# Twelve-part decoder on eight cores: a state-space convolution in fewer, wider matmuls, one quarter of it moved into layer 3, and roundings placed ahead of layer 3's maxima

## The chip, the cores and the metric

One Trainium2 chip, eight cores in two dies of four. Each core computes one of the eight sequences of the batch with the same program; no core waits for another. The metric is device time in microseconds of the slowest core. A core has a matmul engine (PE, with its weight loads as PEld), VectorE (DVE), ScalarE (ACT), GpSimd (POOL) and SyncE (SP), which here only issues transfers. Each engine runs its own list in order and meets the others at semaphores.

## The reference

A decoder of four layers with three parts each (self-attention, a part with the context, a feed-forward), each as x = x + part(layernorm(x)), on x of 8 x 128 x 256. The parts that matter here:

- Layer 2's second part reads the context by plain attention; its feed-forward is a mixture of experts (low-rank corrections of a shared matrix chosen by two of eight experts).
- Layer 3's attention has 16 query heads and 4 key heads; the query's input is h times sigmoid(sum of |h|) per token. Its feed-forward uses weights rounded to -1, 0 and 1: round(w / mean|w|), clipped.
- Layer 3's second part is a long convolution. It depends on x only at its end:

```python
kv = jnp.einsum('bhil,bhjl->bijhl', k_, v_)          # both from the context
y = jnp.fft.irfft(kv_f * kernel_f, n=fft_size)[..., :L]
out = y + kv * D[None, None, None, :, None]
out = jnp.einsum('bijhl,bhil->bjhl', out, q_)        # q_ = layernorm(x)
```

## The kernel before

Everything stays in the core's memory; tiles are 128 partitions (token or feature) by columns. Eight accumulation banks of 128 x 512 words serve every matmul. The order of each engine's work is written out by hand in one function an engine (`tensor_program`, `scalar_program`, `vector_program`, `gpsimd_program`, `sync_program`), and `inc` and `at` name the semaphore counts. On PE, `take(b, ...)` hands out bank b and waits until the reader named at its last take is done with it. `warm(bk, n)` issues n filler matmuls of 128 x 512 bf16 whose result nobody reads; the tables `FILL`, `FILL_MAXIMA`, `FILL_EXP` and `FILL_DOWN` hold how many stand at each place.

**A part** runs so: DVE takes mean and variance of the new x from a bank (`norm`, L1105 to L1109), POOL raises the variance to the power -1/2 (L1588), DVE writes h (L1113), PE transposes h (`features`, L287), ACT copies it out (`hT_copy`, L892), PE projects.

**A softmax** (`softmax_values`) runs so: scores lie in banks 0 to 3 one way round and in 4 to 7 the other way; DVE takes the row maxima of banks 0 to 3 (`maxima`, L1208), PE transposes the maxima (L501), ACT and DVE split them in two parts (L917, L1144, `max_lo`), PE subtracts them with 16 matmuls of 128 columns (nm by pick), ACT takes the exponentials (L957), PE multiplies by the values (E by tables), DVE divides (`normalise`, L1215), and `down` projects back.

**The convolution** (`conv(g)`, four heads of the sixteen in each g) multiplies a 128 x 256 table a head (`toep`, in tile mxraw) by the products of the context (`kv`, also mxraw, made by POOL at L1641). The 128 positions are two halves: the low half of the output needs one product, the high half two. `conv_diagonal` (DVE L1444) first adds D to the table's diagonal, one instruction a head, and all four `conv` wait for all sixteen. `y_copy` on ACT (L982) brings each result out. Before, conv(0) stands ahead of layer 2's context part, conv(1) in it, conv(2) and conv(3) after it, all in `l2x`. `l3x` multiplies y by q (`l3x_products`, L1580: DVE the first half of the columns, POOL the second) and DVE sums (L1455).

**The roundings** of layer 3's feed-forward weights are `ternary(n)`, three DVE instructions of 128 x 1536 each (L1473 to L1477). **The routing** of the experts spreads one-hot rows with eight f32 matmuls (weights `moe_c`, moving `ohT`; seen as w by tables).

## Time and profile before

| | us |
|---|---|
| three runs without a profile | 277.77, 265.07, 277.58 |
| their median | 277.58 |
| the profiled execution's own time | 266.41 |
| its span on the slowest core, core 4 | 264.6 |
| spans of the eight cores | 259.0 to 264.6 |

The span runs from the first to the last instruction of a core; the 1.8 us between 264.6 and 266.41 lie around it. PE is busy for 86% of the span, DVE 60%, ACT 25%, POOL 24%. The page of the profile shows in 40 slices how busy each engine is and which share of full speed the granted PE clock had; a stretch of the timeline shows in order of time what each engine did, what it waited for before, and for how long. A row such as "164.78 2.79 PE ... x24" starts at 164.78 us, lasts 2.79 us and merges 24 records; an f32 matmul leaves two records, a bf16 matmul one. The chain that ended last counts PE for 53% of the span and DVE for 21%.

### The profile page before, as it was taken

Reading aid. Unit: us, or ns where it says so; the run is one execution under the profiler, and the core shown is the slowest. Engines: PE = TensorE matmul, PEld = TensorE weight load, DVE = VectorE, ACT = ScalarE, POOL = GpSimd, SP = SyncE. Lnnn points to the kernel's source line nnn. Section 1 sums busy time; section 2 is a strip of 40 time slices with the busy share of each in tenths; the row PEclk is TensorE's granted clock in tenths of the full one; section 3 lists DMA queues with packets and bytes.
Section 4 is the critical chain, followed back from the end, with each engine's and each line's share of the span. In section 5 each row is a group of like instructions: output and inputs, shape, how many; then the busy total and the mean of one; then the engine's idle time right before and its main releaser. Section 6 shows DMA issues by size and latency. Waiting matters only on the chain.

```text
span 264.6 us, 4542 instructions; the slowest of 8 cores (259.0 to 264.6 us)
## 1 busy us (share of the span) xinstructions
PE 227.0 (86%) x1923; PEld 168.9 (64%) x1923; DVE 158.2 (60%) x334; ACT 65.6 (25%) x144; POOL 63.8 (24%) x63
## 2 busy tenths in 40 slices
PE   6988999999999978566627979999999999598785
PEld 4863746779766666232213957899999967374374
DVE  2568679665548698965696468222654631944812
ACT  2151515140305224112500132202323011121040
POOL 5010004464311372364332400000035000001500
PEclk9799659999999999896898999999999999869999
DMA  5979999897700004900000000600000000000000
GB/s 112 263 198 331 332 335 348 244 311 313 302 17 2 0 2 97 358 5 0 0 1 2 0 2 0 240 0 2 0 2 1 0 2 0 2 0 0 0 2 20
DMA packets 7738, 25.46 MB, mean 96 GB/s; under 512 B 1811, under 2 KB 5139, under 8 KB 6309
## 3 DMA queue, kind: packets, MB, share of 16 engines
q1 hardware_dynamic: 7718, 25.18, 30.0%
q8 instruction: 15, 0.25, 0.4%
q14 instruction: 5, 0.04, 0.1%
HBM read 25.04 MB, written 0.13 MB: 95 GB/s over the span
## 4 chain that ended last, share of the span: by engine, by line
PE 53%; DVE 21%; issue 14%; POOL 6%; ACT 2%; DMA 2%; SPq 0%; POOLq 0%; DVEq 0%; ACTq 0%
PE bank L266 51%; DVE ng L1208 3%; POOL mxw L1593 2%; DVE ng L1168 2%; DMA w<-in_w 2%; POOL E L1580 2%; POOL mxq L1595 1%; DVE h L1113 1%; DVE mxw L1323 1%; DVE mxw L1320 1%; DVE mxw L1318 1%; POOL rstd L1588 1%; DVE mxb L1292 1%; ACT hT L892 1%; DVE mxs L1259 1%
## 5 line engine op out<-in xcount | busy, mean ns | idle before, releaser
L266 PE MATMUL bank<-identb 128*128 128x512 bf16 x182 | 50.5, 416 | 0.5 <-DVE ng L1208 0.4
L1593 POOL TENSOR_TENSOR mxw<-mxw 128x512 f32<-128x512 f32 x13 | 22.2, 1706 | 68.0 <-DVE mxw L1323 63.8
L266 PEld LDWEIGHTS bank<-identb 128*128 128x128 bf16 x182 | 17.8, 106 | 20.1 <-issue 5.5
L1588 POOL TENSOR_TENSOR rstd<-ve,mhalf 128x1 f32<-128x1 f32 x12 | 6.6, 551 | 93.1 <-DVE ve L1109 93.1
L266 PE MATMUL bank<-hT,w 128*128 128x128 f32 x172 | 22.3, 291 | 3.0 <-ACT hT L892 1.8
L266 PEld LDWEIGHTS bank<-hT,w 128*128 128x128 f32 x172 | 21.2, 204 | 4.3 <-issue 2.4
L266 PE MATMUL bank<-nm,pick 128*128 128x128 f32 (+1 forms) x96 | 16.7, 325 | 3.8 <-DVE nm L1144 3.6
L892 ACT COPY hT<-bank 128x128 f32<-128x128 f32 x22 | 4.8, 269 | 57.7 <-PE bank L287 57.7
L266 PEld LDWEIGHTS bank<-nm,pick 128*128 128x128 f32 x96 | 14.1, 223 | 6.9 <-DVE nm L1144 5.3
L1208 DVE TENSOR_REDUCE ng<-bank 128x4 f32<-128x512 f32 x16 | 9.9, 683 | 10.3 <-PE bank L266 10.3
L1595 POOL TENSOR_TENSOR mxq<-mxw 128x512 bf16<-128x512 f32 x12 | 15.6, 1296 | 0.9
L266 PE MATMUL bank<-w1x,w2f 128*128 128x128 f32 x112 | 12.7, 275 | 0.0
L266 PEld LDWEIGHTS bank<-w1x,w2f 128*128 128x128 f32 x112 | 12.6, 192 | 0.0
L1168 DVE TENSOR_REDUCE ng<-bank 128x2 f32<-128x512 f32 x16 | 9.9, 682 | 3.4 <-PE bank L266 3.4
L266 PEld LDWEIGHTS bank<-mxraw 128*128 128x128 f32 x96 | 11.1, 192 | 0.1
L266 PE MATMUL bank<-mxraw 128*128 128x64 f32 x96 | 11.0, 273 | 0.0
L1653 POOL TENSOR_TENSOR E<-E,w1x 128x512 f32<-128x512 f32 (+1 forms) x4 | 4.5, 1133 | 23.5 <-ACT E L990 23.5
L951 ACT ACTIVATE w2f<-bank 128x512 f32<-128x512 f32 x16 | 8.4, 614 | 6.7 <-PE bank L266 6.7
L1113 DVE TENSOR_SCALAR h<-bank,mv,rstd 128x256 f32<-128x256 f32 x8 | 4.4, 544 | 9.5 <-POOL rstd L1588 9.5
L957 ACT ACTIVATE E<-bank 128x512 f32<-128x512 f32 x16 | 8.6, 601 | 5.2 <-PE bank L266 5.2
L677 PE MATMUL bank<-identb,mxq 128*128 128x128 bf16 x48 | 4.4, 227 | 6.4 <-POOL mxq L1595 6.4
L1215 DVE RECIPROCAL o<-bank 128x128 f32<-128x128 f32 x8 | 7.6, 948 | 3.5 <-PE bank L266 3.5
(257 smaller groups left out, 419.6 us busy)
## 6 DMA issues: line engine op xcount, KB each, us to landing
w2f<-in_w2f SPq DMA_DIRECT2D x1, 4104.0 KB, 19.3
mxraw<-in_mx SPq DMA_DIRECT2D x3, 1024.0 KB, 21.1
w0f<-in_w0f SPq DMA_DIRECT2D x3, 1024.0 KB, 15.9
w<-in_t SPq DMA_DIRECT2D x3, 768.0 KB, 7.2
w<-in_w SPq DMA_DIRECT2D x1, 2048.0 KB, 27.5
w0f<-in_w2f SPq DMA_DIRECT2D x1, 2048.0 KB, 7.1
mxraw<-in_ssm SPq DMA_DIRECT2D x1, 2048.0 KB, 10.7
w<-in_w SPq DMA_DIRECT2D x4, 256.0 KB, 4.8
```

The costliest lines, as they stand in the source:

```text
L266: return e.matmul(out, lhsT, rhs, start=start, stop=stop, skip_group_check=True)
L892: e.copy(hT[:, c, :], psum[4 * c][:, 0:128]).then_inc(*inc("hT", L, c))
L951: e.activation(E0[:, u % 2, hd:hd + 2, :], psum[EXPB[u][r]][:, :].rearrange("p (c t) -> p c t", c=2), ACT.Exp, scale=8 ** -0.5).then_inc(* ...
L957: e.activation(E[:, r * 512:r * 512 + 512], psum[4 + r][:, :], ACT.Exp, scale=0.25).then_inc(*inc("exp", L, r))
L1113: e.tensor_scalar(h[:, :], src, mv[:, 0:1], rstd[:, :], ALU.subtract, ALU.mult).then_inc(*inc("norm", L))
L1168: e.tensor_reduce(ng[:, o_:o_ + 2], psum[MAXB[g][r]][:, :].rearrange("p (c s) -> p c s", c=2), AX, ALU.max, negate=True).then_inc(*inc("ne ...
L1208: e.tensor_reduce(ng[:, 4 * r:4 * r + 4], psum[r][:, :].rearrange("p (c w) -> p c w", c=4), AX, ALU.max, negate=True).then_inc(*inc("negma ...
L1215: e.reciprocal(o[:, a * 128:a * 128 + 128], psum[1 + a][:, 128:256]).then_inc(*inc("rec", L, a))
L1580: e.tensor_tensor(pd[:, s, :, :], y5[:, c, s, :, :], qv[:, s, :].unsqueeze(2).broadcast_to([128, 8, 8, 8]), ALU.mult).then_inc(*inc("pq", ...
L1588: e.tensor_tensor(rstd[:, :], ve[:, :], mhalf[:, :], ALU.pow).then_inc(*inc("rstd", L))
L1593: e.tensor_tensor(u, u, c, ALU.add).then_inc(*inc("mxp", *key))
L1595: e.tensor_tensor(dst, u, c, ALU.subtract).then_inc(*inc("mxo", *key))
```

## The change

1. **Convolution.** A head takes two matmuls: the table's first 128 columns against both halves of kv at once (128 columns out), then its second 128 against the first half (64 columns, added to the high half). Before it was three of 64 columns.
2. **Its place.** conv(3) leaves `l2x`; its two halves stand in layer 3's `softmax_values` where fillers stood, one before and one behind the transpose of the maxima, in bank 1. `y_copy(3)` moves on ACT to between layer 3's `max_hi` and its exponentials.
3. **Diagonal.** Six of the sixteen instructions go ahead of `l2_rope`, ten stay behind `max_lo`.
4. **Routing.** Six of the eight spreading matmuls become bf16 (`moe_b` by `ohTb`), with one more small load and one more small ACT copy.
5. **Roundings.** `ternary(1)` and `ternary(2)` go ahead of layer 3's `maxima`.
6. **Fillers.** Layer 3's head 7 to 1, with its first three mask matmuls moved ahead of the transposes; its second 4 to 0; `FILL_EXP` (2 before each of the four products with the values) goes.
7. **Products of y and q**: all four on DVE.

The diff, without the table of constants (the spreading weights split into a bf16 and an f32 table):

```diff
@@ -130,7 +130,8 @@
 
         pick = sb("pick", 16, FR)
         tables = sb("tables", 4096)
-        row, moe_c, alibi = tables[64:65, 0:ROWS], tables[96:112, 0:1024], tables[0:2, 2048:2944]
+        row, moe_c, alibi = tables[64:65, 0:ROWS], tables[96:112, 0:256], tables[0:2, 2048:2944]
+        moe_b = tables[96:112, 256:640].bitcast(BF)
         assert ROWS <= 4096
         iota = sb("iota", 8)
         smT = sb("smT", 2)
@@ -220,7 +221,7 @@
         gqT, hqT = cut(E[:, 1024:1536].bitcast(BF), 8), cut(E[:, 1536:1664].bitcast(BF), 2)
         x2 = sb("x2", 568)
         rt = sb("rt", 112)
-        ohT = w0[96:112, 1920:2176]
+        ohTb, ohTw = w0[96:112, 1920:1984].bitcast(BF), w0[96:112, 2048:2176]
         tc3 = sb("tc3", 12)
 
         mk = MK[:, :].rearrange("p (k c t) -> p k c t", k=3, c=2)
@@ -237,6 +238,7 @@
 
         QBANK = [(0, slice(0, 256)), (1, slice(0, 256)), (7, slice(0, 256)), (7, slice(256, 512))]
 
+        CONVB = (7, 6, 7, 1)
         MAXB = [(0, 1, 2, 3), (4, 5, 6, 0), (1, 2, 3, 7), (1, 2, 7, 1)]
         EXPB = [(5, 6, 0, 4), (5, 6, 0, 4), (1, 7, 5, 6), (0, 4, 2, 1)]
         TURNB = (4, 2)
@@ -253,9 +255,8 @@
         BEFORE = {L: p for p, L in zip(STAGES, STAGES[1:])}
         AFTER = {p: L for p, L in zip(STAGES, STAGES[1:])}
 
-        FILL = {"L0x": 4, "L0F": 8, "L1": 7, "L1x": 10, "L2": 7, "L2x": 1, "L2F": 1, "L3": 7, "L3q": 4, "L3x": 7, "L3F": 8}
+        FILL = {"L0x": 4, "L0F": 8, "L1": 7, "L1x": 10, "L2": 7, "L2x": 1, "L2F": 1, "L3": 1, "L3q": 0, "L3x": 7, "L3F": 8}
         FILL_MAXIMA = {"L0x": 4, "L1": 5, "L1x": 4, "L2": 4, "L3": 5}
-        FILL_EXP = 2
         FILL_DOWN = {"L1": 7, "L1x": 8, "L2": 7, "L3": 7, "L3x": 16}
 
 
@@ -494,13 +495,18 @@
 
             def softmax_values(L):
                 bk = take(0, "maxlo", L)
-                warm(bk, FILL_MAXIMA[L])
+                if L == "L3":
+                    conv(3, (0, 1))
+                else:
+                    warm(bk, FILL_MAXIMA[L])
                 if L == "L1x":
                     mx_weight(6)
                 w.wait_ge(*at("negmax", L, 3))
                 e.transpose(bk[0:16, 0:128], ng[:, 0:16], ident[:, :]).then_inc(*inc("maxT", L))
                 result = ("oT", L, 0)
-                if L != "L1x":
+                if L == "L3":
+                    conv(3, (2, 3))
+                elif L != "L1x":
                     warm(take(1, *result), 2)
                 w.wait_ge(*at("maxlo", L))
                 for r in range(4):
@@ -509,9 +515,8 @@
                         i = mm(psum[4 + r][:, c * 128:c * 128 + 128], pick[:, j:j + 1].broadcast_to([128, 128]), nm[:, 0:128],
                                stop=c == 3)
                     i.then_inc(*inc("cols", L, r))
-                if L == "L1x":
+                if L in ("L1x", "L3"):
                     take(1, *result)
-                warm(psum[1], FILL_EXP)
                 w.wait_ge(*at("v", L))
                 slots = vslotx if L == "L1x" else vslot
                 w.wait_ge(*at("ones16"))
@@ -632,11 +637,11 @@
                 for c in range(4):
                     mm(bq[:, c * 128:c * 128 + 128], alibi[:, c * 128:c * 128 + 128], alibi[:, 640:768], start=c == 0)
                 mm(bk[:, 0:128], alibi[:, 512:640], alibi[:, 768:896], start=True)
+                seed("L3", range(5, 8))
                 features("L3")
                 w.wait_ge(*at("load", "w3"))
                 project(bk, lambda dc, c: l3k[:, dc, :], hT, False, 1, "L3").then_inc(*inc("kz", "L3"))
                 values("L3", take(3, "v", "L3"), l3v, hT, 64)
-                seed("L3", range(5, 8))
                 features("L3q", h, ("gated3",))
                 project(bq, lambda dc, c: l3q[:, dc, c * 128:c * 128 + 128], hT, False, L="L3q").then_inc(*inc("qz", "L3"))
                 seed("L3", (4, 0, 2, 3, 1))
@@ -730,7 +735,6 @@
                 w.wait_ge(*at("x2c"))
                 mm(bk[:, 0:256], x2[:, 256:384], ctok[:, :], True, True).then_inc(*inc("x2o"))
                 conv(2)
-                conv(3)
 
 
             def l2f():
@@ -773,10 +777,10 @@
                 for k in range(3):
                     for c in range(2):
                         out = (bm[:, (2 * k + c) * 128:(2 * k + c) * 128 + 128] if k < 2 else br[:, c * 128:c * 128 + 128])
-                        i = mm(out, moe_c[:, (2 * k + c) * 128:(2 * k + c) * 128 + 128], ohT[:, 0:128],
-                               start=c == 0 and k % 2 == 0, stop=True)
+                        i = mm(out, moe_b[:, (2 * k + c) * 128:(2 * k + c) * 128 + 128],
+                               ohTb, start=c == 0 and k % 2 == 0, stop=True)
                 for k in range(2):
-                    i = mm(br[:, 256 + k * 128:384 + k * 128], moe_c[:, 768 + k * 128:896 + k * 128], ohT[:, 128:256],
+                    i = mm(br[:, 256 + k * 128:384 + k * 128], moe_c[:, k * 128:k * 128 + 128], ohTw,
                            stop=True)
                 i.then_inc(*inc("mkz"))
                 for n in range(2):
@@ -813,17 +817,16 @@
                 i.then_inc(*inc("down", "L2F"))
 
 
-            def conv(g):
-                bk = take(7 - g % 2, "y", g)
+            def conv(g, heads=range(4)):
+                bk = take(CONVB[g], "y", g) if heads[0] == 0 else psum[CONVB[g]]
                 w.wait_ge(*at("kv"))
                 w.wait_ge(*at("dT"))
-                for k in range(4):
+                for k in heads:
                     hd = 4 * g + k
-                    lo, hi = bk[:, k * 128:k * 128 + 64], bk[:, k * 128 + 64:k * 128 + 128]
-                    mm(lo, toep[:, hd, 0:128], kv[:, 0, hd, :], start=k == 0)
-                    mm(hi, toep[:, hd, 128:256], kv[:, 0, hd, :])
-                    i = mm(hi, toep[:, hd, 0:128], kv[:, 1, hd, :], stop=True)
-                i.then_inc(*inc("conv", g))
+                    mm(cut(bk[:, k * 128:k * 128 + 128], 2), toep[:, hd, 0:128], kv[:, :, hd, :], start=k == 0)
+                    i = mm(bk[:, k * 128 + 64:k * 128 + 128], toep[:, hd, 128:256], kv[:, 0, hd, :], stop=True)
+                if heads[-1] == 3:
+                    i.then_inc(*inc("conv", g))
 
             def l3x():
                 features("L3x")
@@ -979,7 +982,7 @@
 
             def y_copy(g):
                 w.wait_ge(*at("conv", g))
-                e.copy(y[:, g * 512:g * 512 + 512], psum[7 - g % 2][:, :]).then_inc(*inc("y", g))
+                e.copy(y[:, g * 512:g * 512 + 512], psum[CONVB[g]][:, :]).then_inc(*inc("y", g))
 
             def attend(L):
                 max_hi(L)
@@ -1064,12 +1067,12 @@
             e.copy(x2[:, 256:384], psum[2][:, 0:128]).then_inc(*inc("x2c"))
             y_copy(1)
             hT_copy("L2F")
-            for g in range(2, 4):
-                y_copy(g)
+            y_copy(2)
             w.wait_ge(*at("rtd"))
             e.activation(rt[:, 65:66], rt[:, 64:65], ACT.Exp).then_inc(*inc("rte"))
             w.wait_ge(*at("ohTz"))
-            e.copy(ohT, psum[0][0:16, 0:256]).then_inc(*inc("ohT"))
+            e.copy(ohTb, psum[0][0:16, 0:128]).then_inc(*inc("ohT"))
+            e.copy(ohTw, psum[0][0:16, 128:256]).then_inc(*inc("ohT"))
             w.wait_ge(*at("mkz"))
             e.copy(MK[:, 0:512], psum[1][:, :]).then_inc(*inc("MK", 0))
             e.copy(MK[:, 512:768], psum[3][:, 0:256]).then_inc(*inc("MK", 2))
@@ -1089,7 +1092,9 @@
             w.wait_ge(*at("vz", "L3"))
             hT_copy("L3q")
             q_copy("L3", 1)
-            attend("L3")
+            max_hi("L3")
+            y_copy(3)
+            exps("L3")
             hT_copy("L3x")
             x_copy("L3")
             hT_copy("L3F")
@@ -1438,9 +1443,9 @@
                 w.wait_ge(*at("feat", "L3", 1))
                 e.tensor_scalar(h[:, :], h[:, :], q8s[:, 11:12], None, ALU.mult).then_inc(*inc("gated3"))
 
-            def conv_diagonal():
+            def conv_diagonal(heads):
                 w.wait_ge(*at("load", "toep"))
-                for hd in range(H):
+                for hd in heads:
                     e.scalar_tensor_tensor(out=toep[:, hd, 0:128], in0=x2[:, 0:128], scalar=x2[:, 520 + hd:521 + hd],
                                            in1=toep[:, hd, 0:128], op0=ALU.mult, op1=ALU.add).then_inc(*inc("dT"))
 
@@ -1449,8 +1454,7 @@
                 w.wait_ge(*at("y", 3))
                 for c in range(2):
                     pd = E[:, c * 1024:c * 1024 + 1024].rearrange("p (h j i) -> p h j i", h=H, j=8)
-                    if c == 0:
-                        l3x_products(e, c)
+                    l3x_products(e, c)
                     w.wait_ge(*at("pq", c, 1))
                     e.tensor_reduce(o[:, c * 128:c * 128 + 128].rearrange("p (h j) -> p h j", h=H), pd, AX, ALU.add
                                     ).then_inc(*inc("pd"))
@@ -1538,10 +1542,11 @@
             mx_out(gq[:, 512:1024], 2, 16, ("i", 1))
             l2x()
             norm_sum("L2")
+            conv_diagonal(range(6))
             l2_rope()
             maxima("L2")
             max_lo("L2")
-            conv_diagonal()
+            conv_diagonal(range(6, H))
             normalise("L2")
             norm_sum("L2x")
             l2x_scores()
@@ -1551,10 +1556,10 @@
             w.wait_ge(*at("norm", "L3"))
             l3_gate()
             k_copy("L3", 2, 128)
+            ternary(1)
+            ternary(2)
             maxima("L3")
-            ternary(1)
             max_lo("L3")
-            ternary(2)
             normalise("L3")
             norm_sum("L3x")
             l3x()
@@ -1578,7 +1583,7 @@
             for half in range(2):
                 s = slice(8 * half, 8 * half + 8)
                 e.tensor_tensor(pd[:, s, :, :], y5[:, c, s, :, :], qv[:, s, :].unsqueeze(2).broadcast_to([128, 8, 8, 8]),
-                                ALU.mult).then_inc(*inc("pq", c, half, sem=("vec_step", "pool_moe")[c]))
+                                ALU.mult).then_inc(*inc("pq", c, half))
 
 
         def gpsimd_program(e, w):
@@ -1658,9 +1663,6 @@
             e.tensor_tensor(gated[:, 0:FH * 128], X[0][:, 0:FH * 128], X[1][:, 0:FH * 128], ALU.add).then_inc(*inc("zf"))
             rstd_of("L3")
             rstd_of("L3x")
-            w.wait_ge(*at("hT", "L3x", 1))
-            w.wait_ge(*at("y", 3))
-            l3x_products(e, 1)
             rstd_of("L3F")
 
 
@@ -1699,6 +1701,7 @@
             load(x2[:, 520:536], IN["l3D"].partition_broadcast(128), "toep")
             load(x2[:, 0:128], IN["c_anti"], "toep")
             load(moe_c, IN["c_moe"], "moe_c")
+            load(moe_b, IN["c_moeb"].bitcast(BF), "moe_c")
             load(iota[:, :], IN["c_iota"], "moe_c")
             load(alibi, IN["c_alibi"], "alibi")
             w.wait_ge(*at("pv0", 3))
```

PE around conv(0), from layer 2's back projection (w,oT) to the scores with the context (ctxT,hT); mxraw rows are the convolution, identb rows with 512 columns fillers. Before:

```order
L266 MATMUL bank<-w,oT 128x256 x2
L266 MATMUL bank<-mxraw 128x64 x12
L266 MATMUL bank<-identb 128x512
L287 MATMUL bank<-ident,h 128x128 x2
L266 MATMUL bank<-ctxT,hT 128x128 x2
```

And now:

```order
L267 MATMUL bank<-w,oT 128x256 x2
L267 MATMUL bank<-mxraw 128x128
L267 MATMUL bank<-mxraw 128x64
L267 MATMUL bank<-mxraw 128x128
L267 MATMUL bank<-mxraw 128x64
L267 MATMUL bank<-mxraw 128x128
L267 MATMUL bank<-mxraw 128x64
L267 MATMUL bank<-mxraw 128x128
L267 MATMUL bank<-mxraw 128x64
L267 MATMUL bank<-identb 128x512
L288 MATMUL bank<-ident,h 128x128 x2
L267 MATMUL bank<-ctxT,hT 128x128 x2
```

Twelve matmuls became eight in the same place, with the transposes of h behind them.

DVE in layer 3, from the gated h to the split of the maxima; the rows of 128x1536 are the roundings, the row of 128x4 x4 the maxima. Before:

```order
L1439 TENSOR_SCALAR h<-h,q8s 128x256
L1203 COPY kT<-bank 128x128
L1208 TENSOR_REDUCE ng<-bank 128x4 x4
L1473 TENSOR_SCALAR w<-w,tc 128x1536
L1475 TENSOR_SCALAR w<-w 128x1536
L1477 TENSOR_SCALAR w<-w 128x1536
L1144 TENSOR_TENSOR nm<-bank,nm 16x128
```

And now:

```order
L1444 TENSOR_SCALAR h<-h,q8s 128x256
L1208 COPY kT<-bank 128x128
L1477 TENSOR_SCALAR w<-w,tc 128x1536
L1479 TENSOR_SCALAR w<-w 128x1536
L1481 TENSOR_SCALAR w<-w 128x1536
L1477 TENSOR_SCALAR w<-w,tc 128x1536
L1479 TENSOR_SCALAR w<-w 128x1536
L1481 TENSOR_SCALAR w<-w 128x1536
L1213 TENSOR_REDUCE ng<-bank 128x4 x4
L1149 TENSOR_TENSOR nm<-bank,nm 16x128
```

Nothing stands between the maxima and their split any more; both roundings stand ahead of the maxima.

PE in layer 3's softmax, from the second half of the scores (qT,kT) to the product with the values (E,tables). Before:

```order
L266 MATMUL bank<-qT,kT 128x128 x16
L266 MATMUL bank<-identb 128x512 x5
L501 MATMUL bank<-ident,ng 16x128
L266 MATMUL bank<-identb 128x512 x2
L266 MATMUL bank<-nm,pick 128x128 x16
L266 MATMUL bank<-identb 128x512 x2
L266 MATMUL bank<-E,tables 32x128 x32
```

And now:

```order
L267 MATMUL bank<-qT,kT 128x128 x16
L267 MATMUL bank<-mxraw 128x128
L267 MATMUL bank<-mxraw 128x64
L267 MATMUL bank<-mxraw 128x128
L267 MATMUL bank<-mxraw 128x64
L505 MATMUL bank<-ident,ng 16x128
L267 MATMUL bank<-mxraw 128x128
L267 MATMUL bank<-mxraw 128x64
L267 MATMUL bank<-mxraw 128x128
L267 MATMUL bank<-mxraw 128x64
L267 MATMUL bank<-nm,pick 128x128 x16
L267 MATMUL bank<-E,tables 32x128 x32
```

The convolution stands where five and two fillers stood, and the last two fillers are gone.

## Rows read from the trace of the kernel before

**Rows 1.** The page: granted PE clock in 40 slices of the span, in tenths.
```profile
PEclk9799659999999999896898999999999999869999
```

**Rows 2.** Timeline of PE, layer 2 to routing: start, us, what [idle before <-releaser].
```profile
164.78 2.79 PE L266 MATMUL bank<-mxraw 128*128 128x64 f32 x24
...
167.62 0.38 PE L287 MATMUL bank<-ident,h 128*128 128x128 f32 x2
...
168.79 2.79 PE L266 MATMUL bank<-mxraw 128*128 128x64 f32 x24
171.42 0.28 PE L728 MATMUL bank<-ident,x 128*128 128x128 f32 x1
...
172.65 5.47 PE L266 MATMUL bank<-mxraw 128*128 128x64 f32 x48
...
178.17 0.38 PE L287 MATMUL bank<-ident,h 128*128 128x128 f32 x2
```

**Rows 3.** Timeline of DVE, the same stretch.
```profile
157.52 4.29 DVE L1444 SCALAR_TENSOR_TENSOR mxraw<-x,mxraw 128x128 f32<-128x128 f32 x16
...
166.48 0.55 DVE L1113 TENSOR_SCALAR h<-bank,mv,rstd 128x256 f32<-128x256 f32 x1 [0.66 <-POOL rstd L1588]
...
174.93 0.41 DVE L1113 TENSOR_SCALAR h<-x,mv,rstd 128x256 f32<-128x256 f32 x1 [0.67 <-POOL rstd L1588]
```

**Rows 4.** Timeline of ACT: the exponential of layer 2's context part.
```profile
169.83 0.40 ACT L1061 ACTIVATE x<-x 128x128 f32<-128x128 f32 x1 [0.70 <-DVE x L1367]
```

**Rows 5.** Timeline of DVE: the end of layer 1's softmax.
```profile
86.90 0.29 DVE L1217 TENSOR_TENSOR oT<-bank,o 128x128 f32<-128x128 f32 x1
```

**Rows 6.** Timeline of PE in the experts: spreading, and 28 matmuls of 128 columns.
```profile
185.09 2.05 PE L266 MATMUL bank<-w,tables 16*128 16x128 f32 x16
...
202.49 6.50 PE L266 MATMUL bank<-mxT,w0f 128*128 128x128 f32 x56
```

**Rows 7.** Timeline of PE in the attentions of layer 2 and layer 3.
```profile
157.54 2.00 PE L266 MATMUL bank<-nm,pick 128*128 128x128 f32 x16 [0.23 <-DVE nm L1144]
...
159.92 1.95 PE L266 MATMUL bank<-E,tables 128*32 128x128 f32 x64
...
214.55 1.68 PE L266 MATMUL bank<-identb 128*128 128x512 bf16 x7
...
219.23 0.38 PE L287 MATMUL bank<-ident,h 128*128 128x128 f32 x2
...
229.93 3.68 PE L266 MATMUL bank<-nm,pick 128*128 128x128 f32 x16 [2.52 <-DVE nm L1144]
...
234.42 3.00 PE L266 MATMUL bank<-E,tables 128*32 128x128 f32 x64
```

**Rows 8.** Timeline of DVE in layer 3's attention.
```profile
217.33 0.35 DVE L1439 TENSOR_SCALAR h<-h,q8s 128x256 f32<-128x256 f32 x1
...
224.16 2.48 DVE L1208 TENSOR_REDUCE ng<-bank 128x4 f32<-128x512 f32 x4 [6.28 <-PE bank L266]
226.56 1.01 DVE L1473 TENSOR_SCALAR w<-w,tc 128x1536 f32<-128x1536 f32 x1
...
229.59 0.28 DVE L1144 TENSOR_TENSOR nm<-bank,nm 16x128 fp32r<-16x128 f32 x1
```

**Rows 9.** Windows of 3 us: busy time of each engine, granted clock (PEclk), DMA.
```profile
99.00:102.00 3.00, 1.81 (x16) 1.33 (x15) 2.31 (x5) 1.05 (x3) 2.19 (x2) 1.00 0.00 0
...
231.00:234.00 3.00, 3.00 (x15) 2.58 (x14) 1.88 (x2) 2.15 (x4) 0.00 (x0) 0.50 0.00 0
```

**Rows 10.** Timeline of DVE, a sum of two tiles while POOL rests.
```profile
139.81 0.69 DVE L1281 TENSOR_TENSOR mxw<-mxw 128x512 f32<-128x512 f32 x1
```

**Rows 11.** Timeline of DVE and POOL: products of y and q, and their sums.
```profile
244.12 3.22 DVE L1580 TENSOR_TENSOR E<-w0f,hT 128x512 f32<-128x512 f32 x2 [0.89 <-ACT hT L892]
247.38 2.52 DVE L1455 TENSOR_REDUCE o<-E 128x128 f32<-128x1024 f32 x2
...
244.17 4.48 POOL L1580 TENSOR_TENSOR E<-w0f,hT 128x512 f32<-128x512 f32 x2 [1.51 <-ACT hT L892]
```

9 lines of the change are left out of this document (5 added, 4 removed).

## The prediction

> **What bounds the kernel now.** I read the page first, then the chain of waits, then the timeline of each engine from layer 2 on, where the change lies. The page gives a span of 264.6 us on the slowest core, and a granted PE clock that is near full but for a few dips [rows 1]. The last dip (the 6 near the end) lies in layer 3's softmax, so the reader should go there. A first pass over the stretch shows three kinds of limit. From layer 2's attention to the end of the experts PE works nearly without a gap: after conv(2) and conv(3) the transposes start at 178.17, though h was ready at 174.93 + 0.41 = 175.34 [rows 2, 3]. In layer 3's softmax PE waits 2.52 us for the split of the maxima, which stands on DVE behind a rounding [rows 7, 8]. At the very end DVE and POOL multiply y by q beside one another, each slowly [rows 11].
>
> **The change part by part.** All times are of core 4's profiled execution.
>
> *Convolution.* 24 records of 64 columns take 2.79 us and 48 take 5.47, so 0.114 to 0.116 us a record; 56 records of 128 columns take 6.50, 0.116 a record [rows 2, 6]. A record costs the same at either width, so what counts is how many there are: 16 in place of 24 for four heads, 1.85 us in place of 2.79. The Trainium skill, TensorE: Matmul & The Clock Gate, section "Back-to-back issue gap", lets a matmul's cost go with its columns, which would make three of 64 cost as much as one of 128 and one of 64, and the convolution's own saving nil; the same page's section on LDWEIGHTS gives about P/1.2 ns for P weight columns, an estimate of 107 ns for 128. The trace agrees with the second, for its 64-column records are no shorter than its 128-column ones.
>
> *conv(0).* It starts at 164.78 and holds PE until the one filler and the transposes at 167.62, while h is ready at 166.48 + 0.55 = 167.03 [rows 2, 3]. Now PE is free near 166.9 and h ends the wait: transposes at 167.08, gain 0.55.
>
> *conv(1).* The transpose of the exponentials waits behind it until 171.42; they are ready at 169.83 + 0.40 plus the sum's readout of 0.1, so about 170.3 in the old times, and 169.8 once the chain ahead is 0.55 earlier [rows 2, 4]. conv(1) now starts at 168.24 and frees PE at about 170.0: further gain 0.9.
>
> *conv(2) and conv(3).* 5.47 us become 1.85, and the transposes then wait for h, 175.34 against 178.17 less the start of 0.1: gain 2.8. conv(3)'s rest of 3.62 is more than that, and 0.7 us of PE idle is left there.
>
> *Diagonal.* Sixteen take 4.29 us and end at 161.81, right before the divisions [rows 3]; ten end 1.6 us sooner. That alone gains nothing, since PE reaches the back projection over its own fillers, but it lets the next item count. The six that go ahead of the rope take 1.6 us in a DVE pause of 3 us; POOL makes kv there. With POOL beside it DVE took 1.61 us for a product that takes 0.69 alone [rows 10, 11]; even at that ratio the six end near 148.9, and the rope's later work has slack of about 1 us. Cost nothing, at worst 0.4. The Trainium skill, SBUF — State Buffer, section "Who interferes with whom", says that a DVE instruction with two SBUF inputs contends with a GpSimd instruction that reads SBUF, and that the loser waits the whole instruction out. By that rule the six could sit out both of POOL's kv instructions and end near 149.9, and the total would be up to 0.4 higher.
>
> *Two fillers before the values.* Seven fillers end 1.52 us after their start (the next row starts at 216.07), 0.217 each [rows 7], so two are 0.43. In layer 2 the whole of it is on PE's path: gain 0.43. In layer 1 DVE's last division ends at 86.90 + 0.29 = 87.19 [rows 5] and the second half of the back projection needs it; that leaves 0.4. In layer 1's cross attention DVE is the limit, gain nothing. What DVE does behind layer 1 (scales and block roundings up to the block feed-forward) is one unbroken row of work, so the 0.4 is carried. Together 0.8.
>
> *Routing.* Sixteen f32 records take 2.05 us, and the matmuls behind wait for none of them [rows 6]. Now four f32 records, 0.5, and six bf16 matmuls. The nearest rows: a filler of 512 columns at 0.217, a quarter of which is 0.054, and an f32 record at 0.128. So 0.3 to 0.8 for the six; I take 0.55, as weight loads stand between them. Gain 1.0 (0.75 to 1.2), all on PE's unbroken path to layer 3. The second ACT copy is hidden under four matmuls of the shared matrix (1.9 us); without that cover it would cost 0.25. The extra load is 24 KB on SP's list ahead of layer 3's weights, issued some 100 us before its use: nothing.
>
> *Head of layer 3.* Six of seven fillers (1.3) go and three mask matmuls (0.65) come in, so the first transposes go forward 0.6 and wait for h. Behind them the other four fillers and the three masks go too (1.5): the second transposes then wait for the gated h, which ended at 217.33 + 0.35 = 217.68 and is 0.6 earlier, 217.1 against 219.23 before [rows 7, 8]. ACT's copy of the values is late next and takes 0.3 of it. Rows for the maxima would come at 222.35 instead of 224.16. But two roundings now stand there: from DVE's copy of k at 217.35, six instructions; three took from 226.56 to 229.59, 3.0 us [rows 8], so they end at 223.35, and the maxima run to 225.83 instead of 226.64. Gain 0.8.
>
> *From the maxima to the subtraction.* Before, the split started at 229.59, after 3 us of rounding. Now only transpose, ACT copy and split follow, each 0.25 to 0.3 us (the split is 0.28 [rows 8]) with 0.06 between, about 1.0. conv(3)'s first half waits for bank 1, which the second maximum frees near 224.6, and ends at 225.55, before the transpose at 225.9; its second half ends at 226.9. So the subtraction starts at 226.9 instead of 229.93: a further gain of 2.2. y_copy(3) on ACT (0.6) holds the first exponential by about 0.15.
>
> *The clock.* The subtraction runs 3.68 us for 32 records' worth and the values 3.00, at a granted clock of 0.50, that is 1.2 GHz; before that it was at 2.4 GHz, and it fell after PE had stood idle for 2.52 us [rows 7, 9]. In layer 2 the same two took 2.00 and 1.95 at the full clock [rows 7]. Now PE's longest pause there is about 1.45 us, and between 223.2 and 226.9 it is busy for about 2.1 of 3.7 us. The nearest row is 99 to 102 us: busy for 1.81 of 3, clock 1.00 [rows 9]. I take it that the clock stays at 2.4 GHz: subtraction and values end at 226.9 + 4.05 = 230.95 instead of 237.35, of which 3.35 is new (0.45 of that the two fillers). All eight cores' windows show this same dip, so the slowest core gains it whichever it is.
>
> *Products of y and q.* Before: DVE 3.22 and 2.52, POOL 4.48 beside it, from 244.12 to 249.90 [rows 11]. Now four products in a row on DVE with two sums: at 0.69 each [rows 10], less overlap of 0.08, 2.5 + 2.5 = 5.1 us, gain 0.6. If the slowness of 1.61 lies in the strided read of y and not in POOL, they take 6.4 + 2.5 = 9.0 and cost 3.2. POOL's own two took 2.24 each where its others of this size take 1.27, so both were slowed and I take the first.
>
> Sum: 0.55 + 0.9 + 2.8 + 0.8 + 1.0 + 0.8 + 2.2 + 3.35 + 0.6 = 13.0 us. Span 264.6 - 13.0 = 251.6; against the profiled execution's 266.41 this is **253.4**. The three runs' median is 277.58, 11.2 above the profiled execution, while the lowest, 265.07, is 1.3 below it. No row explains 11.2 us, so the sum goes by the profiled execution and the range takes in such a distance.
>
> **The rivals.**
>
> A. *The clock falls again in layer 3's softmax.* For it: short waits near 110 us ended in a fall too [rows 1]. Against it: rows 9's first line. Then the subtraction takes 3.68 and the values 3.00 in place of 3.95: 253.4 + 2.7 = 256.1.
>
> B. *The products are slow by themselves*: 253.4 + 0.6 + 3.2 = 257.2. For it only that both were never seen apart.
>
> C. *The convolution goes by columns*, so that its matmuls save nothing. The mechanism: 12 x 64 columns against 4 x 128 + 4 x 64, both 768. conv(0) and conv(1) then gain nothing (1.45 lost), conv(2) still hides, conv(3)'s second half pushes the subtraction by 0.45: 253.4 + 1.9 = 255.3. The equal prices of both widths speak against it [rows 2, 6]. The column rule of the Trainium skill's page TensorE: Matmul & The Clock Gate, cited above, would give this case.
>
> D. *Slower: the clock stays at 1.2 GHz through layer 3's whole attention.* The place is its head, where ten fillers go and PE waits three times within 3 us. The price is one us for each us of PE work on the path: from the first projection to the back projection about 13.6 us (projections 3.2, masks 1.1, scores 2.1, subtraction and values 4.0, the rest 3.2). Then 253.4 + 13.6 = 267.0. It decides from 13.0 us of PE work at the low clock on. Against it: those pauses are 0.3 us each, and before the head stands 30 us of dense work.
>
> E. *The parts are in place but do not add up*, since some other engine takes the path in layer 2: half the layer 2 gains lost, 253.4 + 2.1 = 255.5.
>
> **How the numbers follow.** Forecast 0.62, with its own range 251.0 to 256.0 (the bounds of routing, of the fall of small waits, and the 1.3 by which the lowest run is below the profile). A 0.13, B 0.09, C 0.05, E 0.06, D 0.05. The forecast and A, B, C and E are all more than 2% below 266.41, that is below 261.1; within 2% is about what a measurement of this kernel can't tell from no change. D lies mostly within 2%, with a part beyond. So faster 0.94, same 0.04, slower 0.02. The range goes from 250.5 to 266.0: the low end is the forecast with the lowest run's distance and the better bounds; the high end takes in A and B together (259.9) and the distance that the median of the runs shows from the profiled execution (253.4 + 11.2 = 264.6, with 1.4 for A's part in it).
>
> **What would show each step.** In the profile of the changed kernel: 16 records of convolution in about 1.85 us, three times in layer 2; transposes ahead of the experts right behind h, with some 0.7 us of PE idle; spreading in about 1.05 us; maxima of layer 3 with no idle time before them, behind the roundings; the split about 1 us behind the last maximum; PEclk without the dip near slice 35, and the subtraction in about 2.0 us; four products on DVE near 0.65 us each. The prediction is wrong if the subtraction still takes 3.7 us, if the convolution's records of 128 columns are longer than those of 64, or if the products stay at 1.6.

## The result and the profile after

The changed kernel takes 261.45 us, median of six runs (257.03 to 263.30); the kernel before took 266.82 beside it (265.07 to 277.77). In three of the six runs of the changed kernel, the profiled one among them, two cores of one die were held back as a whole (in the profile cores 2 and 3, at a granted clock of 0.81 from 146 us on), so the ratio is taken from the other runs: 0.9706, with a 95% interval of 0.9657 to 0.9755. That is 7.8 us less. The forecast was 13.0 less.

| | before | after |
|---|---|---|
| span of the slowest core, profiled | 264.6 (core 4) | 261.3 (core 2, at 0.81) |
| slowest core, the other runs | 261.8 to 265.3 | 255.2, 255.8, 258.5 |
| shortest core, any run | 258.4 to 260.3 | 250.1 to 250.4 |

After's page, first line and granted clock in 40 slices:

```profile
span 261.3 us, 4419 instructions; the slowest of 8 cores (250.1 to 261.3 us)
...
PEclk9999999999999997956979888888888888888888
```

The row of 8s is core 2's; the six cores outside that pair are the ones to read, and of them I show 1, 4, 5 and 7. Layer 2 on core 1, PE (start, length, what, idle time before and its releaser), against [rows 2]:

```profile
159.28 1.89 PE L267 MATMUL bank<-mxraw 128*128 128x128 f32 x16
...
161.57 0.44 PE L288 MATMUL bank<-ident,h 128*128 128x128 f32 x2 [0.19 <-DVE h L1118]
...
162.81 1.90 PE L267 MATMUL bank<-mxraw 128*128 128x128 f32 x16
164.54 0.28 PE L733 MATMUL bank<-ident,x 128*128 128x128 f32 x1
...
165.77 1.89 PE L267 MATMUL bank<-mxraw 128*128 128x128 f32 x16
...
168.51 0.44 PE L288 MATMUL bank<-ident,h 128*128 128x128 f32 x2 [0.63 <-DVE h L1118]
...
175.48 1.00 PE L267 MATMUL bank<-w,tables 16*128 16x128 bf16 x10
```

Each conv takes 1.89 us instead of 2.79, PE now waits for h ahead of the experts (0.63 idle), and the spreading takes 1.00 instead of 2.05. Layer 3's softmax, same core, against [rows 7]:

```profile
213.84 1.63 PE L267 MATMUL bank<-mxraw 128*128 128x128 f32 x8 [1.36 <-DVE ng L1213]
215.26 0.42 PE L505 MATMUL bank<-ident,ng 128*16 128x128 f32 x1
215.48 1.81 PE L267 MATMUL bank<-mxraw 128*128 128x128 f32 x8
217.04 2.25 PE L267 MATMUL bank<-nm,pick 128*128 128x128 f32 x16
219.22 1.96 PE L267 MATMUL bank<-E,tables 128*32 128x128 f32 x64
```

PE stands idle for 1.36 us ahead of conv(3), and conv(3)'s halves then take 1.63 and 1.81 instead of some 1.0 each: the clock fell, and came back within the subtraction. On core 4 it did not come back (timeline of PE, then its window of 3 us: busy time of each engine, granted clock, DMA):

```profile
217.76 3.65 PE L267 MATMUL bank<-nm,pick 128*128 128x128 f32 x16
221.35 3.64 PE L267 MATMUL bank<-E,tables 128*32 128x128 f32 x64
```
```profile
219.00:222.00 3.00, 3.00 (x26) 2.83 (x29) 0.00 (x0) 2.23 (x4) 0.00 (x0) 0.50 0.00 0
```

On core 5, with the same pause of 1.37 us, nothing fell, and the subtraction took 2.00 us:

```profile
215.19 1.08 PE L267 MATMUL bank<-mxraw 128*128 128x128 f32 x8 [1.37 <-DVE ng L1213]
...
217.23 2.00 PE L267 MATMUL bank<-nm,pick 128*128 128x128 f32 x16
```

So of the six cores one kept the clock, three (0, 1, 6) had a short fall and two (4, 7) a long one. The one that kept it, core 5, had lost 1.62 us earlier, in the experts (37.91 in the table below). Then the products of y and q on DVE, core 1, against [rows 11], and what PE did meanwhile:

```profile
227.87 2.06 DVE L1585 TENSOR_TENSOR E<-w0f,hT 128x512 f32<-128x512 f32 x2 [0.89 <-ACT hT L895]
229.96 1.22 DVE L1459 TENSOR_REDUCE o<-E 128x128 f32<-128x1024 f32 x1
231.10 2.04 DVE L1585 TENSOR_TENSOR E<-w0f,hT 128x512 f32<-128x512 f32 x2
233.18 1.22 DVE L1459 TENSOR_REDUCE o<-E 128x128 f32<-128x1024 f32 x1
```
```profile
234.45 1.05 PE L267 MATMUL bank<-ident,o 128*128 128x128 f32 x4 [2.13 <-DVE o L1459]
235.29 3.27 PE L267 MATMUL bank<-identb 128*128 128x512 bf16 x8
```

A product takes 1.02 us, not 0.69; PE waits 2.13 us for the last sum, and its next eight fillers take 3.27 us where they take 1.89 at the full clock.

**The whole path, stretch by stretch.** Starts of PE's marker instructions, us from one to the next. Core 7 of after comes late to its first marker (69.67 us), as core 4 of before did (69.10; 63.6 to 67.2 on its other cores), so these two are the fair pair for the slowest core; core 5 is the one on which layer 3 kept its clock.

| from, to | before, core 4 | forecast gain | after, core 7 | after, core 5 |
|---|---|---|---|---|
| layer 1 subtraction, next transposes | 12.14 | 0.4 | 11.84 | 11.85 |
| layer 2 subtraction, transposes for the context | 10.08 | 0.98 | 9.03 | 9.03 |
| to the exponentials' transpose | 3.80 | 0.9 | 2.96 | 2.96 |
| to the experts' transposes | 6.75 | 2.8 | 3.97 | 3.98 |
| to layer 3's transposes | 37.90 | 1.6 | 36.29 | 37.91 |
| to the query's transposes | 3.16 | 1.5 | 1.72 | 1.73 |
| to the subtraction | 10.70 | 0.9 | 10.17 | 9.36 |
| to the transposes behind layer 3's attention | 13.36 | 3.35 | 13.59 | 9.75 |
| to the sum matmuls | 6.67 | 0.6 | 7.41 | 7.41 |
| to the last transposes | 2.85 | 0 | 3.66 | 3.95 |
| layer 1's first marker to the last | 183.71 | 13.0 | 176.92 | 174.25 |

The first marker is layer 1's transposes of h. Three stretches are left out of the rows and are in the last line: together they took 76.30 us before and 76.28 and 76.32 after.

Up to layer 3's first transposes core 7 gained 6.6 of the 6.7 us forecast. Behind them it gained 0.2 of 6.35, and core 5 gained 4.5. In all core 7 gained 6.8 and core 5 9.5.

### The profile page after: what moved, and what is told of

It reads as the page before. It is cut to its first block, busy times and chain, and to the rows that moved or that the text cites. A ratio compares the mean times of both kernels' runs of the same rounds, so it can differ in the third digit from the quotient of the medians.

```text
span 261.3 us, 4419 instructions; the slowest of 8 cores (250.1 to 261.3 us)
## 1 busy us (share of the span) xinstructions
PE 226.8 (87%) x1859; PEld 171.4 (66%) x1860; DVE 161.5 (62%) x336; ACT 65.4 (25%) x145; POOL 59.2 (23%) x61
## 4 chain that ended last, share of the span: by engine, by line
PE 61%; DVE 26%; POOL 5%; issue 3%; ACT 2%; DMA 2%; SPq 0%; DVEq 0%; POOLq 0%; ACTq 0%
PE bank L267 59%; DVE ng L1213 3%; POOL mxw L1598 2%; DVE ng L1173 2%; DMA w<-in_w 2%; DVE E L1585 2%; POOL mxq L1600 1%; DVE h L1118 1%; DVE mxw L1328 1%; DVE mxw L1325 1%; DVE mxw L1323 1%; ACT hT L895 1%; POOL rstd L1593 1%; DVE mxb L1297 1%; DVE o L1459 1%
## 5 line engine op out<-in xcount | busy, mean ns | idle before, releaser
L267 PE MATMUL bank<-identb 128*128 128x512 bf16 x157 | 44.4, 425 | 0.5 <-DVE ng L1213 0.4
L267 PEld LDWEIGHTS bank<-identb 128*128 128x128 bf16 x157 | 16.1, 108 | 19.4 <-issue 10.3
L267 PE MATMUL bank<-nm,pick 128*128 128x128 f32 (+1 forms) x96 | 14.5, 296 | 1.2 <-DVE nm L1149 0.9
L267 PE MATMUL bank<-w1x,w2f 128*128 128x128 f32 x112 | 15.1, 308 | 0.0
L267 PEld LDWEIGHTS bank<-w1x,w2f 128*128 128x128 f32 x112 | 15.0, 223 | 0.0
L267 PEld LDWEIGHTS bank<-nm,pick 128*128 128x128 f32 x96 | 12.4, 200 | 3.6 <-DVE nm L1149 2.3
L1110 DVE BATCH_NORM_STATS2 stats<-bank 128x6 f32<-128x256 f32 x8 | 3.4, 431 | 12.1 <-PE bank L267 12.1
L267 PE MATMUL bank<-hT,w2f 128*128 128x128 f32 x72 | 10.3, 310 | 0.0
L267 PEld LDWEIGHTS bank<-hT,w2f 128*128 128x128 f32 x72 | 9.9, 223 | 0.2
L682 PEld LDWEIGHTS bank<-identb,mxq 128*128 128x128 bf16 x48 | 3.4, 103 | 9.8 <-POOL mxq L1600 8.6
## 6 DMA issues: line engine op xcount, KB each, us to landing
mxraw<-in_ssm SPq DMA_DIRECT2D x1, 2048.0 KB, 13.4
w<-in_w SPq DMA_DIRECT2D x4, 256.0 KB, 5.2
```

What stands on the lines that cost most here:

```text
L267: return e.matmul(out, lhsT, rhs, start=start, stop=stop, skip_group_check=True)
L682: i_ = e.transpose(bb[:, to:to + 128], mxq[i % 2][:, q * 128:q * 128 + 128], identb[:, :])
```

## Experiments

**One part alone: the wider matmuls on the kernel before.** The edit in `conv`, with conv(3) left in its old place:

```diff
-                    mm(lo, toep[:, hd, 0:128], kv[:, 0, hd, :], start=k == 0)
-                    mm(hi, toep[:, hd, 128:256], kv[:, 0, hd, :])
-                    i = mm(hi, toep[:, hd, 0:128], kv[:, 1, hd, :], stop=True)
+                    mm(cut(bk[:, k * 128:k * 128 + 128], 2), toep[:, hd, 0:128], kv[:, :, hd, :], start=k == 0)
+                    i = mm(bk[:, k * 128 + 64:k * 128 + 128], toep[:, hd, 128:256], kv[:, 0, hd, :], stop=True)
```

> The kernel before with the convolution's wide matmuls alone, everything in its old place. By the number of records: conv(0) and conv(1) 1.85 us each in place of 2.79, conv(2) and conv(3) 3.7 in place of 5.47; from layer 2's subtraction to the experts' transposes 0.5 + 0.9 + 1.8 = 3.2 us less than 20.6, time 1.2% below the kernel before. By the number of columns (the rival of the prediction): no difference.

263.31 us, ratio 0.9885 (0.9861 to 0.9909). From layer 2's subtraction to the experts' transposes 17.47 to 17.48 us on all eight cores against 20.64: 3.17 less. The timeline of PE on core 4 shows 32 records in 3.68 us where 48 took 5.47 [rows 2]:

```profile
172.07 3.68 PE L266 MATMUL bank<-mxraw 128*128 128x128 f32 x32
```

At these widths the price goes by the number of matmuls. Rival C falls. In time it is 1.15% less, clear of no change though under 2%.

**GpSimd's half of the products given back**, on the changed kernel:

```diff
-                    l3x_products(e, c)
+                    if c == 0:
+                        l3x_products(e, c)
...
-                                ALU.mult).then_inc(*inc("pq", c, half))
+                                ALU.mult).then_inc(*inc("pq", c, half, sem=("vec_step", "pool_moe")[c]))
...
+            w.wait_ge(*at("hT", "L3x", 1))
+            w.wait_ge(*at("y", 3))
+            l3x_products(e, 1)
```

> The changed kernel with one part undone: GpSimd again makes the second half of the products of y and q beside VectorE. Theory 1 (the four products on VectorE last 1.02 us each, so PE waits 2.13 us for the sums, its clock falls, and eight fillers at the low clock hold the next transposes): from the transposes of layer 3's convolution part to those of its feed-forward 9.5 us as before, in place of 11.3, so 1.8 us less per core and about 0.7% less in all. Rival (the low clock there has another cause and the products only moved the wait): the products' pair back at 3.2 us, but the stretch still near 10.6 us, so under 0.8 us gained.

257.18 us, ratio 0.9627 (0.9579 to 0.9675). Transposes to sum matmuls 6.67 us, and 2.85 to the last transposes, on all eight cores: 9.52 against 11.07 to 11.36 on the six cores. Core 1, PE:

```profile
234.37 0.71 PE L267 MATMUL bank<-ident,o 128*128 128x128 f32 x4 [1.38 <-DVE o L1460]
234.92 1.89 PE L267 MATMUL bank<-identb 128*128 128x512 bf16 x8
```

Part 7 of the change cost 0.74 directly, and up to 1.1 through PE's clock. The long fall in the softmax stayed, on four of eight cores.

**One rounding ahead of the maxima instead of two:**

```diff
             ternary(1)
-            ternary(2)
             maxima("L3")
             max_lo("L3")
+            ternary(2)
```

> The changed kernel with one rounding (weights w3) ahead of layer 3's maxima and the other (w2) behind their split. Theory 1 (the two roundings hold VectorE past the scores, PE pauses about 2.2 us in one or two pieces between scores and convolution, and its clock falls in or behind conv(3)): maxima start some 1.2 us earlier relative to the query's transposes, the pause in front of conv(3) falls from 1.36 to about 0.4 us, the clock stays at 2.4 GHz, and from the query's transposes to the subtraction 8.2 to 8.5 us in place of 9.4 to 10.7; behind it no core takes 3.65 us for the subtraction. About 2 us less on most cores, 5 on those that had the long fall. Rival (the clock falls because the fillers at the head and before the values are gone, whatever the pause): the maxima start earlier by 1.2 us, but conv(3) or the subtraction still run at 1.2 GHz on most cores, and only about 1 us is gained.

255.18 us, ratio 0.9587 (0.9556 to 0.9617). Query transposes to subtraction 8.55 us on all eight cores (9.36 to 10.68 in the changed kernel), the subtraction 2.00 on all eight. Core 1, PE and DVE:

```profile
214.32 1.08 PE L267 MATMUL bank<-mxraw 128*128 128x128 f32 x8 [0.56 <-DVE ng L1213]
...
216.36 2.00 PE L267 MATMUL bank<-nm,pick 128*128 128x128 f32 x16
```
```profile
212.88 2.49 DVE L1213 TENSOR_REDUCE ng<-bank 128x4 f32<-128x512 f32 x4 [2.01 <-PE bank L267]
```

DVE now waits 2.01 us for the scores where it was late, and PE's pause ahead of conv(3) is 0.56 instead of 1.37. The second rounding had cost 0.8 by itself and brought the clock falls; the fillers stayed out here, so their absence alone doesn't bring them. The eight fillers behind the sums were slow on two cores only (3 and 7), though DVE's products, and PE's pause for them, were unchanged.

**Both edits together.**

> Both of the two before. Theory 1: the gains add, 3.5 to 4 us on most cores below the changed kernel, some 247 us for the undisturbed cores and 252 to 254 for the slowest. Rival (they share one cause, so that the second gives little once the first is in): about 2 us.

252.97 us, ratio 0.9483 (0.9455 to 0.9510), the lowest median here: its interval lies below that of the changed kernel (0.9657 to 0.9755). Shortest core 245.5 to 246.5. Both repairs show on all eight cores, 8.55 and 6.67 + 2.85. Core 1, PE:

```profile
222.72 2.00 PE L267 MATMUL bank<-nm,pick 128*128 128x128 f32 x16
...
239.15 0.71 PE L267 MATMUL bank<-ident,o 128*128 128x128 f32 x4 [1.39 <-DVE o L1460]
```

**One rounding ahead of the maxima, on the kernel before**, as the only edit:

```diff
-            maxima("L3")
             ternary(1)
+            maxima("L3")
             max_lo("L3")
```

> The kernel before with a single edit: the first of layer 3's two late roundings ahead of the maxima instead of behind them. Theory 1: the split comes 2.4 us sooner, PE's pause of 2.52 us falls to about 0.25, the clock stays at 2.4 GHz, and subtraction, fillers and values take 2.0, 0.5 and 1.9 in place of 3.7, 1.0 and 2.7 to 3.0; from the query's transposes to the subtraction 8.3 in place of 10.7 us, from there to the next transposes 10.2 in place of 13.0. In all 5 us or 2% below the kernel before. Rival (the clock falls there whatever the pause): 2.4 us or 0.9% alone.

260.07 us, ratio 0.9794 (0.9688 to 0.9900). Query transposes to subtraction 8.40 instead of 10.70; subtraction 2.00 on all eight cores where it was 3.67 or 3.68 on all eight; from there to the next transposes 10.2 instead of 12.9 to 13.4. The interval of the ratio leaves no doubt that the kernel is faster, but not by how much: by 1.0 to 3.1%. Core 0, PE:

```profile
223.67 2.00 PE L266 MATMUL bank<-nm,pick 128*128 128x128 f32 x16 [0.23 <-DVE nm L1144]
226.05 1.96 PE L266 MATMUL bank<-E,tables 128*32 128x128 f32 x64
```

One moved rounding frees 5.1 us on this core (10.70 - 8.40, and 13.01 - 10.21). It is the largest gain here of any part tried by itself.

**Ten more fillers under the products**, on the changed kernel: `FILL_DOWN` of L3x from 16 to 26.

> The changed kernel with 26 fillers in place of 16 while VectorE makes products and sums of layer 3's convolution part; the products stay all on VectorE. Theory 1 (the eight fillers behind the sums run at 1.2 GHz because PE paused for 2.13 us): the pause is gone, the sums' matmuls start at the same distance of 7.4 us from the transposes, and the next transposes follow at 2.85 us in place of 3.7 to 3.95: 1 us less per core, 0.4%. Rival: the stretch stays at 3.7 to 3.95.

256.40 us, ratio 0.9667 (0.9535 to 0.9798). Behind the sums 2.85 us on all eight cores, with DVE's 7.41 unchanged. Core 1, PE:

```profile
234.29 5.78 PE L267 MATMUL bank<-identb 128*128 128x512 bf16 x26
240.04 0.71 PE L267 MATMUL bank<-ident,o 128*128 128x128 f32 x4
240.59 1.89 PE L267 MATMUL bank<-identb 128*128 128x512 bf16 x8
```

With the pause filled the clock holds on all eight, so the slow fillers hang on the pause; by the kernel with one rounding the pause alone doesn't always bring them. In the two kernels further down in which DVE reads y in order the pause is 0.61, and these fillers take 1.89 on all sixteen cores. Four of eight cores still had the long fall in the softmax.

**The fillers back**, on the kernel with both edits: `FILL` of L3 7 and L3q 4, and the two of `FILL_EXP`.

> The version with one rounding ahead and GpSimd's share of the products, with every filler put back that the change took away at layer 3's head (7 and 4) and before the values (2 each). Theory 1 (the removed fillers did nothing for the clock once the long pauses are gone; they only held PE): head of layer 3 from the experts' transposes to the query's transposes 2 us longer (38.0 becomes 40), 0.4 us more in layers 1, 2 and 3, so about 3 us slower than without them, 1.2% of the time, with a clock no higher in layer 3. Rival (they keep the clock up elsewhere, above all in layer 1's cross attention): fewer cores with a subtraction of 3.67 us there, and the slowest core no slower than without them.

254.45 us, ratio 0.9580 (0.9499 to 0.9662). The shortest core went from 245.5 to 248.2, so taking them out is worth 2.7 there, and from the first marker to the last 3.1 (173.05 against 169.95 on core 0); the medians differ by 1.5, and the intervals touch.

**Two more fillers in layer 1's cross-attention**, on the kernel with both edits: `FILL_MAXIMA` of L1x from 4 to 6.

> The version with one rounding ahead and GpSimd's share, with two more fillers (6 in place of 4) in layer 1's cross attention, in the 0.53 us in which PE waits for the last maximum. Theory 1 (the fall of the clock in that softmax, which costs 1.5 to 2 us and comes on some cores and not on others, follows from PE's pauses there): the subtraction takes 2.0 us on all or all but one core, and the slowest core gains up to 1.5 us. Rival (the fall is set by what comes before, above 91 us): as many cores as now, two to five of eight, show 3.67 us, and the time is unchanged.

253.02 us, ratio 0.9524 (0.9444 to 0.9603): no gain. One core of eight had the slow subtraction there and three without the two fillers. But from that subtraction to layer 2's transposes five of eight took 45.7 to 46.3 us where the others took 44.2, and five of eight did so without the fillers.

**The diagonal back in one piece**, on the changed kernel:

```diff
-            conv_diagonal(range(6))
...
-            conv_diagonal(range(6, H))
+            conv_diagonal(range(H))
```

> The changed kernel with all sixteen diagonal instructions behind layer 2's split of the maxima again, none ahead of the rope. Prediction's step (the six cost nothing ahead of the rope, and without the move VectorE's divisions would hold the back projection): VectorE ends the sixteen 4.3 us behind the split, the second division's output comes 0.4 to 0.5 us after PE's fillers are done, and from layer 2's subtraction to the next transposes 9.3 to 9.5 us in place of 9.02; from layer 2's own transposes to its subtraction 12.36 us unchanged. Rival (the six do cost ahead of the rope, beside GpSimd's kv products): that stretch becomes shorter than 12.36 by up to 0.4 us, and the two cancel.

258.29 us in a single run, too little for a ratio. Layer 2's subtraction to the next transposes 9.54 instead of 9.03; the stretch ahead, from layer 2's transposes to its subtraction, 12.37 either way. The sixteen hold the divisions (DVE, core 1):

```profile
153.54 4.29 DVE L1449 SCALAR_TENSOR_TENSOR mxraw<-x,mxraw 128x128 f32<-128x128 f32 x16
157.75 0.95 DVE L1220 RECIPROCAL o<-bank 128x128 f32<-128x128 f32 x1
```

The reciprocal stands right behind, without an idle time of its own. So the split diagonal carries 0.5 us: without it the two fillers taken from ahead of the values would have bought nothing, and the 0.54 that is left is conv(0)'s, as with the wider matmuls alone (9.54 or 9.55 there too). Six of the eight cores kept the clock in layer 3's softmax, with the pause of 1.37 us unchanged.

**Why a product takes 1.02 us.** Two kernels with other values in the product, on the changed kernel. In the first y is read in the order in which it lies; in the second a plain stretch of y stands for the repeated q:

```diff
-            y5 = y[:, :].rearrange("p (h c i j) -> p c h j i", c=2, i=8, j=8)
+            y5 = y[:, :].rearrange("p (h c j i) -> p c h j i", c=2, i=8, j=8)
```
```diff
-                e.tensor_tensor(pd[:, s, :, :], y5[:, c, s, :, :], qv[:, s, :].unsqueeze(2).broadcast_to([128, 8, 8, 8]),
+                e.tensor_tensor(pd[:, s, :, :], y5[:, c, s, :, :],
+                                y[:, half * 512:half * 512 + 512].rearrange("p (h j i) -> p h j i", h=8, j=8),
```

> The changed kernel, with y read in the order in which it lies in memory by the four products of y and q on DVE (the two inner axes exchanged, so the values of the product are others; everything else is as it was). One product took 1.02 us there with GpSimd idle, where other two-tile instructions of 128x512 take 0.69. Theory: the price is the read of y in steps of 8 words; then a pair takes about 1.4 us instead of 2.06, and sum matmuls come 1.3 us sooner after the transposes of h (6.1 instead of 7.41). Rival: the price is the repeated read of q (each eight values read eight times) or the four-axis form as such; then a pair stays at 2.04 to 2.06.

> The changed kernel, with the second factor of the four products of y and q read from a plain stretch of 512 words of the y tile instead of q repeated eight times; y is still read in steps of 8 words (the values of the product are others). Theory (the strided read of y is the price): a pair stays at 2.04 to 2.06 us. Rival (the repeated q is the price): a pair takes about 1.4 us. If both this kernel and the one with y in its own order stay at 2.06, it is the four-axis form; if both fall, the two add up.

Core 5 of each, DVE, the unstrided y first:

```profile
228.90 1.29 DVE L1585 TENSOR_TENSOR E<-w0f,hT 128x512 f32<-128x512 f32 x2 [0.89 <-ACT hT L895]
```
```profile
232.35 2.07 DVE L1585 TENSOR_TENSOR E<-w0f 128x512 f32<-128x512 f32 x2 [0.89 <-ACT hT L895]
```

1.29 for two against 2.07: the read of y in steps of 8 words is the price, and the repeated q is free. Transposes to sums took 5.89 and 7.42. The times (262.89, median of three, and 260.48, of two) say nothing here.

**y turned on ACT instead**, with one rounding and DVE alone on the products:

```diff
-                e.copy(y[:, g * 512:g * 512 + 512], psum[CONVB[g]][:, :]).then_inc(*inc("y", g))
+                e.copy(y[:, g * 512:g * 512 + 512].rearrange("p (a j i) -> p a j i", j=8, i=8),
+                       psum[CONVB[g]][:, :].rearrange("p (a i j) -> p a j i", i=8, j=8)).then_inc(*inc("y", g))
```

> The changed kernel with ternary(2) behind the split of the maxima (one rounding ahead of the maxima), all four products of y and q on DVE as in the changed kernel, and y turned where ACT copies it out of the banks: y_copy reads a bank of 512 columns in steps of 8 words and writes it in the order in which the products read it, so that DVE reads y in plain order. The result is the reference's. Theory (the strided read of y on DVE was the price, and on ACT such a read is cheap or beside other work): a pair of products 1.28 us, transposes of h to sum matmuls 5.89 us, and 2.85 to the next transposes, 8.74 together against 9.52 with GpSimd's half back and 11.2 in the changed kernel; query transposes to subtraction 8.55 as with one rounding; the copies of y stay near 0.6 us; time near 252.2, 0.8 below the 252.97 of the kernel with both edits. Rival: ACT's copy pays for the stride as DVE did, 0.3 or more a copy; y_copy(0) and y_copy(1) are beside other work but y_copy(3) stands ahead of the exponentials, so 0.3 to 0.6 come back and the time is 252.5 to 253.

255.09 us, ratio 0.9547 (0.9502 to 0.9592): above both the 252.2 expected and the rival's 252.5 to 253. Core 1, ACT and DVE:

```profile
214.93 0.59 ACT L985 COPY w0f<-bank 128x512 f32<-128x512 f32 x1 [0.58 <-PE bank L267]
```
```profile
225.30 1.29 DVE L1586 TENSOR_TENSOR E<-w0f,hT 128x512 f32<-128x512 f32 x2 [0.89 <-ACT hT L895]
```

ACT reads the bank in steps at no price (0.59 to 0.62, as before), and every core takes 5.88 or 5.89 + 2.85, so that the whole path is 169.14 on core 0 against 169.95 with both edits. Its shortest core, 243.8 to 244.6 in the runs of the ratio, is the shortest of all kernels here (245.5 to 246.5 with both edits); its slowest was not, and the metric is the slowest. In the profiled run core 2 needs 169.17 us from layer 1's first marker to the last and core 1 169.14, but core 2's first marker stands at 72.31 and core 1's at 64.07. Between 20 and 55 us the granted clock of core 2 was 0.76, that of core 1 1.00 (windows of 35 us, core 2 first):

```profile
20.00:55.00 35.00, 33.92 (x271) 20.41 (x272) 24.73 (x43) 10.57 (x22) 5.53 (x4) 0.76 0.79 258
```
```profile
20.00:55.00 35.00, 33.41 (x324) 22.86 (x323) 30.10 (x53) 13.41 (x27) 10.75 (x8) 1.00 0.94 309
```

So it fell in layer 0, whose matmuls neither the change nor any experiment touches. Over the 14 profiles, before's among them, all 13 cores whose first marker comes later than 68 us had spent 8.0 to 17.1 us between 10 us and that marker at a granted clock of 0.50, and no other core as much; core 4 of before and core 7 of after are among them; no core without such time came later than 66.3. Which core it is differs from profile to profile, and what sets it off is open; the intervals of this kernel and of the one with both edits (0.9455 to 0.9510) touch, and which is faster stays open.

## Why the prediction came out as it did

The kernel became faster, as forecast, but by 7.8 us instead of 13.0, and the runs without such a held pair took 257.03 to 260.33, where the forecast alone had 251.0 to 256.0. By the prediction's own steps:

- **Convolution and layer 2.** conv(1) gave 0.84 (forecast 0.9), conv(2) and conv(3) 2.78 (2.8), conv(0) with the two fillers 1.05 (0.98). PE waits for h 0.63 us where 0.7 was forecast.
- **Fillers in layer 1.** 0.30, where 0.4 was taken.
- **Diagonal.** "Cost nothing" held, and that it "lets the next item count" is shown by putting it back. Core 1, DVE and POOL:

```profile
140.04 4.46 DVE L1449 SCALAR_TENSOR_TENSOR mxraw<-x,mxraw 128x128 f32<-128x128 f32 x6
```
```profile
139.51 3.79 POOL L1646 TENSOR_TENSOR mxraw<-w 128x1024 f32<-128x1024 f32 x2
```

Six take 4.46 us beside GpSimd, ten take 2.71 alone. Core 1 of after is 5.00 us ahead of core 4 of before here (transposes of layer 2 at 140.18 and 145.18), so the ratio taken in the sum had the six end at 143.9. The rule cited from the Trainium skill, SBUF — State Buffer, section "Who interferes with whom", had them end at 144.9. They ended at 144.50, 1.2 behind GpSimd's, between the two and a little nearer to the rule. The first two took 3.41 of the 4.46:

```profile
140.04 3.41 DVE L1449 SCALAR_TENSOR_TENSOR mxraw<-x,mxraw 128x128 f32<-128x128 f32 x2
```

Their end, 143.45, lies 0.15 behind that of GpSimd's two, and the other four took 0.27 each as when alone. So the trace agrees with the rule: two instructions sat out one of GpSimd's each. The ratio of 1.61 to 0.69 spread that wait over all six. The total did not move: 12.37 us from the transposes to the subtraction with the six there and without.

- **Routing and the head.** The stretch from the experts to layer 3 gave 1.61 of 1.6, the query's transposes 1.44 of 1.5. But on core 5 of after the first is 37.91 again: the 32 records at 169.44 took 5.44 us, on core 1 3.82. That is a clock fall (0.50 from 170 to 173 us) 1.5 us behind the start of the transposes, ahead of which PE now pauses for 0.63 us. It showed on one or two cores in nine of the ten kernels that have this pause and the fillers out. It showed on none of the eight cores with the fillers back, which have the pause too, and on none of before, of the wider matmuls alone or of the moved rounding alone, which don't have it. No term of the sum held it; what sets it off is open.
- **The step that failed first: "I take it that the clock stays at 2.4 GHz".** It stayed on one of the six cores. The cause was in the sum's own working: two roundings end after the scores are there (by 0.8 us: the maxima start 5.90 us behind the query's transposes on core 1, and 5.07 with one rounding), so PE pauses 1.37 us ahead of conv(3). That pause was in the working ("about 1.45 us") and was weighed by one stretch at the full clock [rows 9], which foretold nothing here. With a pause of 0.56 the clock held on 40 of 40 cores (five kernels). With 1.36 to 1.38, over six kernels and without cores 2 and 3 of after, it held on 14 of 46, fell for a short time on 12 and for a long one on 20. So between these two lengths the pause decides whether a fall can come, and something else whether it does. The two falls hang together: on all seven of the 46 cores that had fallen in the experts the clock held here, on the other 39 it held on seven; why is open. Against core 5, over the two stretches around the subtraction, a short fall costs 1.4 us (cores 0, 1 and 6) and a long one 4.6 (cores 4 and 7: 0.8 and 3.8). Rival A is what happened on two cores. It had been given 0.13 as if all cores did the same; but the time is that of the slowest of eight, and each profile of a kernel with that pause shows a long fall on at least one core. Subtraction and values took 7.29 us there and 3.96 on core 5: 3.3, where rival A had 2.7.
- **The maxima.** The roundings delayed them as forecast: the maxima follow at 212.42 with no idle time. To the subtraction 1.34 was gained on core 5 (forecast 0.9), so where the clock held this term was too small.
- **The step that failed second: "at 0.69 each".** The products take 1.02, since the read in steps costs and GpSimd's presence was only part of the 1.61. Forecast 0.6 gained, 0.74 lost. Rows 10 is the same size in plain order; it was the wrong nearest row. Rival B had the right reason and too high a price (1.61 each). (The forecast's "2.5 + 2.5 = 5.1" is 5.0; that is not where the miss lies.)
- **What no step held:** the fillers behind the sums. PE's pause grew from 1.38 to 2.13 us and they slowed, 0.8 to 1.1 us.

In the sum for core 7: 6.8 gained of 13.0; missing are 3.6 in the clock term, 0.4 ahead of it, 1.3 in the products, and 0.8 behind them, with 0.1 elsewhere. The forecast's wide range (250.5 to 266.0) held the time because it took in A and B together, 6.5 us, where 6.2 went missing on core 7. That the two are so near is in part luck: the clock cost more than A had (3.6 and not 2.7), the products less than B had (1.3 and not 3.8), and the fillers behind the sums were in neither.

## What to carry to other kernels

Work moved ahead of a wait is free only up to the moment its input arrives: one rounding of 3 us fitted in the gap ahead of the maxima (5.1 us gained on a core), the second ran 0.8 us over and cost the clock. When the clock hangs on a pause, price it on the slowest of the cores: a fall on two cores in eight is enough to set the kernel's time. Take an instruction's price from a row with the same access pattern, not only the same size, and move a stepped read to the engine that does it free (here ACT, 0.59 us either way). And read kernels from marker to marker beside the time of the slowest core: what sets that core apart here is often 4 to 8 us that it lost ahead of layer 1, as much as whole parts of the change give.

## What the runs showed of the hardware

- With the same program and the same pause of 1.37 us PE stayed at 2.4 GHz on one core, fell to 1.2 GHz for some 3 us on three, and for the whole subtraction and values on two. With the pause at 0.56 us it fell there on none of 40 cores.
- A product on DVE with one f32 input read in steps of 8 words took 1.02 us for 128x512, with that input in order 0.64; a copy out of a bank on ACT took 0.59 to 0.62 either way.
- With GpSimd beside it the stepped product went from 1.02 to 1.61 us, and two small DVE instructions of 0.27 us took 3.41 together beside two of GpSimd's (3.79).
- The cores that came latest to layer 1 (first marker later than 68 us, 13 of 112) were those whose granted clock had been 0.50 for 8.0 to 17.1 us in layer 0, in all kernels alike.
- From the subtraction in layer 1's cross-attention to layer 2's transposes most cores took 44.2 us, but one to five of eight 45.7 to 46.3, in every kernel here, before too. Two more fillers did not change it (five of eight with them and without). Its cause stays open.
